# Laying the last half batches and the routing tail of an attention and expert kernel anew

**Profile.** How to read it: one execution, slowest core, us unless ns; L and a number is a source line. 1 busy time by engine, 2 the same in 40 slices (tenths; PEclk the granted TensorE clock), 3 DMA queues, 4 the chain that set the end, 5 groups by cost and what they waited for, 6 DMA issues and landing times. The chain is left out here.

```text
span 1125.7 us, 20490 instructions
## 1 busy us (share of the span) xinstructions
PE 986.2 (88%) x5994; PEld 569.8 (51%) x5995; DVE 780.4 (69%) x2460; ACT 570.7 (51%) x938; POOL 436.4 (39%) x568
## 2 busy tenths in 40 slices
PE   4898999998999999999999877318999999999995
PEld 2454433333333333333332323317888888888884
DVE  3657688886898889988889854665555555555552
ACT  1454466664766667666576794434333333333331
POOL 1332232222225334253342445433555555555553
PEclk9999999998999999999999988558999999999998
DMA  4396295444257453664534407432444444444443
GB/s 152 123 231 159 95 156 89 68 65 110 38 112 142 61 131 73 112 142 64 136 65 151 178 27 250 198 111 52 80 80 79 83 80 82 80 81 80 81 78 51
DMA packets 85692, 118.96 MB, mean 106 GB/s; under 512 B 16017, under 2 KB 60566, under 8 KB 83958
## 3 DMA queue, kind: packets, MB, share of 16 engines
q1 hardware_dynamic: 68918, 91.03, 35.0%
q0 software_dynamic: 16704, 27.08, 13.6%
HBM read 77.02 MB, written 39.53 MB: 104 GB/s over the span
## 5 line engine op out<-in xcount | busy, mean ns | idle before, releaser
L808 ACT ACTIVATE att_prob<-att_ps 128x384 f32<-128x384 f32 (+2 forms) x384 | 303.0, 812 | 169.5 <-PE att_ps L729 166.9
L609 PE MATMUL att_ps<-att_ks,att_qs 96*128 96x512 bf16 (+3 forms) x768 | 247.3, 334 | 31.8 <-DVE att_negmax L1126 17.9
L1124 DVE CUSTOM_DVE_ANT_0 att_masked<-att_ps,mask 128x128 bf16<-128x128 f32 (+3 forms) x512 | 236.2, 482 | 17.2 <-PE att_ps L609 16.3
L729 PE MATMUL att_ps<-att_qs,att_ks 98*128 98x512 bf16 (+3 forms) x768 | 238.9, 333 | 10.0 <-ACT att_prob L808 8.2
L1002 POOL TENSOR_SCALAR_AFFINE_SELECT att_prob<-att_prob 128x256 f32<-128x256 f32 x256 | 109.2, 427 | 333.7 <-ACT att_prob L808 332.3
L609 PEld LDWEIGHTS att_ps<-att_ks,att_qs 96*128 96x128 bf16 x768 | 75.1, 98 | 248.2 <-issue 65.7
L1126 DVE TENSOR_REDUCE att_negmax<-att_ps 128x1 f32<-128x512 f32 x256 | 175.5, 686 | 28.6 <-PE att_ps L609 24.2
L706 PE MATMUL att_ps<-att_prob,att_vs 128*32 128x512 f32 (+3 forms) x1536 | 168.5, 512 | 1.4 <-POOL att_prob L1002 1.1
L1736 POOL DMA_INDIRECT exp_gb<-batch_gates,exp_batch x71 | 70.0, 986 | 164.2 <-DVE exp_y L1753 90.7
L1727 POOL DMA_INDIRECT out<-exp_y,exp_token x71 | 112.6, 1586 | 28.9 <-issue 21.4
L1770 DVE TENSOR_TENSOR exp_h<-exp_h,exp_ps 128x512 f32<-128x512 f32 x71 | 48.9, 688 | 104.9 <-PE exp_ps L1649 104.9
(11 more groups left out here) (193 smaller groups left out, 1505.0 us busy)
## 6 DMA issues: line engine op xcount, KB each, us to landing
att_qs<-q_parts SPq DMA_DIRECT2D x96, 128.0 KB, 4.6
att_ks<-k_parts SPq DMA_DIRECT2D x96, 128.0 KB, 7.2
exp_x<-x_by_expert SPq DMA_DIRECT2D x71, 129.0 KB, 2.1
wu<-in_wu SPq DMA_DIRECT2D x8, 1024.0 KB, 7.5
q_parts<-prj_parts SPq DMA_DIRECT2D x16, 384.0 KB, 2.5
k_parts<-prj_parts SPq DMA_DIRECT2D x16, 384.0 KB, 2.6
prj_x<-in_x SPq DMA_DIRECT2D x8, 512.0 KB, 5.3
rte_x<-in_x SPq DMA_DIRECT2D x8, 512.0 KB, 5.0
```

The source lines that it names most:

```text
L609: return nc.tensor.matmul(ps[:, bank, 0:n], qs[g][0:PRODUCTS * DH, head, qt * P:(qt + 1) * P], ks[g][0:PRODUCTS * DH, head, k0:k0 + n], st ...
L729: ins = nc.tensor.matmul(ps[:, bank, at:at + width], ks[g][0:ROWS, head, kt * P:(kt + 1) * P], qs[g][0:ROWS, head, q0:q0 + width], start=T ...
L808: nc.scalar.activation(prob[s % 2][:, head, 0:n], ps[:, ST + 2 * (c % 2):ST + 2 * (c % 2) + 2, :].rearrange("p a n -> p (a n)")[:, 0:n], A ...
L1124: return nc.vector.tensor_tensor_reduce(masked[v][:, 0:n], ps[:, bank, 0:n], keep["mask"][:, BLK - n:], -1.0, -MASKED, ALU.add, ALU.min, out)
```

**Starting point.**

| what | us |
|---|---|
| median of 3 runs | 1128.76 |
| lowest and highest run | 1126.45 to 1130.81 |
| the profiled execution, its own time | 1127.69 |
| its span in the trace | 1125.7 |
| last attention matmul starts | 684.81 |
| first expert load is issued | 751.93 |

**Task.**

```python
h = _layernorm(x) * (1 + ca) + sa
x = x + ga * attention(h, wq, wk, wv, wo)          # causal softmax, heads joined, then wo
h = _layernorm(x) * (1 + cb) + sb
xn = rms_norm(h, norm_scale)
scores = xn @ w_router.T
scores_topk, idx = top_k(scores, 2); weights = softmax(scores_topk)
up = xn @ w_up[expert].T; u, gate = split(up, 2)   # for both chosen experts
down = (u * silu(gate)) @ w_down[expert].T
x = x + gb * (sum(down * weights) + h)
```

**Change tried.** Half batch 5 starts 8 steps earlier, and its scatters come at step 50 of it and not 66. In every half batch the projection comes one step later, the transposes two steps later, and what follows them one step later. Half batch 6 now does its division at steps 16 and 19 of the last group, its projection on TensorE at steps 22 and 23, and its addition of x there as well; the sums of the last group are inverted by VectorE straight from the output tile for both halves, and fetched from there. Of the up weights' high halves ScalarE makes four in the loop, not eight, and VectorE makes two of its own; up weights are loaded in another order. In the end stage the order on VectorE, ScalarE and GpSimd is new (squares before transposes, GpSimd's powers ahead of the scatters, the products of both halves earlier), the tile table is worked out with fewer dependent operations, and four more low halves stand at its very end.

```diff
 def first_step(h):
 
-    return STEPS * (2 * h + 3) + 14
+    return STEPS * (2 * h + 3) + 14 - 8 * (h == INSIDE - 1)
 
...
-OP_AT, XT_AT, SC_AT, RK_AT = (16, 18), (32, 34), 38, 42
-AFTER = [("op", 6, 0), ("op", 6, 1), ("op", 7, 0), ("op", 7, 1), ("xt", 6, 0), ("xt", 6, 1), ("sc", 6), ("rk", 6),
+OP_AT, XT_AT, SC_AT, RK_AT = (17, 19), (34, 36), 39, 43
+LAST_OP = STEPS - 2
+AFTER = [("op", 7, 0), ("op", 7, 1), ("xt", 6, 0), ("xt", 6, 1), ("sc", 6), ("rk", 6),
          ("xt", 7, 0), ("xt", 7, 1), ("sc", 7), ("rk", 7)]
 
...
         order += [("sc", h)] if rel == SC_AT else []
         order += [("rk", h)] if rel == RK_AT else []
-    return order
+    return order + ([("op", INSIDE, c - LAST_OP)] if i == GROUPS - 1 and c >= LAST_OP else [])
 
...
         FIRST_BANKS = [6, 7]
-        SPLIT_ORDER = (0, 1, 2, 3, 6, 7, 4, 5)
+        SPLIT_ORDER = (0, 1, 2, 3, 7, 6, 4, 5)
...
+            def last_recips():
+
+                heads, cols = H - HPG, H * BLK // P
+                parts = heads * BLK // cols
+                for u in range(2):
+                    sp.wait_ge(o_stored[u], FREE + 16 * OUTS * (GROUPS - 1))
+                    sp.dma_start(sums_end[0:parts, u], dram["sums"][B - 1, u, 0:heads].rearrange("h (a s) -> (h a) s", s=cols)).then_inc(rt["sums_in"], 16)
+                sp.wait_ge(rt["recip_ready"], INSIDE + 1)
+                for u in range(2):
+                    sp.dma_start(dram["recips"][B - 1, u, 0:heads].rearrange("h (a s) -> (h a) s", s=cols), sums_end[0:parts, u]).then_inc(
+                        rt["recip_stored"], 16)
+                sp.wait_ge(rt["recip_stored"], 16 * (INSIDE + 2))
+                sp.wait_ge(rt["chosen_ready"], INSIDE)
+                sp.wait_ge(rt["ms_ready"], 2 * INSIDE)
+                for u in range(2):
+                    load_rc(INSIDE + u, heads)
+
+            def load_last_rows(h, recips):
+
+                sp.wait_ge(rt["last_recip_ready"], h - INSIDE + 1)
+                for head in range(HPG):
+                    at = (HPG + head) * DH
+                    sp.dma_start(rc(h)[at:at + DH, 1, :], recips[2 * DH * head + DH:2 * DH * (head + 1), :]).then_inc(
+                        last_rc_in[h - INSIDE], 16)
...
             def body(b, g, nxt):
                 i = G * b + g
-                h = (i - 3) // 2 if i % 2 and i >= 3 else None
+                h = (i - 3) // 2 if i % 2 and 3 <= i < GROUPS - 1 else None
                 if i == GROUPS - 1:
-                    sp.wait_ge(o_stored[1], FREE + 16 * OUTS * i)
-                    load_sums(INSIDE + 1, INSIDE, 12)
-                    sp.wait_ge(rt["ms_ready"], 2 * INSIDE)
-                    return_recips(INSIDE + 1, INSIDE, 12)
+                    last_recips()
+                    load_x(INSIDE)
+                if h == INSIDE - 1:
+                    begin_half(h)
+                    return_recips(h)
                 store_out(g, b, 0)
                 if i % G == 1:
                     load_gate_row(i // G)
-                if h is not None:
+                if i == GROUPS - 1:
+                    load_last_rows(INSIDE, wo[:].rearrange("p c d -> p (c d)"))
+                    change_rows(INSIDE)
+                    load_x(INSIDE + 1)
...
-            for head in range(HPG):
-                at = (HPG + head) * DH
-                sp.dma_start(rc(INSIDE + 1)[at:at + DH, 1, :], out_sb[0][2 * DH * head + DH:2 * DH * (head + 1), :]).then_inc(rt["rc_in"], 16)
+            load_last_rows(INSIDE + 1, out_sb[0])
+            load_up(6)
             sp.wait_ge(rt["stats_ready"], 2 * INSIDE + 1)
             load_up(4)
             sp.wait_ge(rt["ot_ready"], 4 * B)
...
+                        take_squares(h, rel // 37)
+                    if rel == 45 or rel == 46:
+                        take_xn(h, rel - 45)
+                    if rel == 47:
                         take_ratio(h)
...
+                m = (STEPS * i + c - STEPS * (GROUPS - 2) - 19) // 2
+                if c % 2 and 0 <= m < 2 * KC:
                     up_high(m)
-                m = (STEPS * i + c - STEPS * (GROUPS - 1) - 5) // 2
-                if c % 2 and 0 <= m < 2 * KC:
-                    if m == 0:
-                        act.wait_ge(pv_done[1], FREE + NU // 2 * (GROUPS - 1))
-                    up_high(2 * KC + m)
...
+                up_high(m)
             act.wait_ge(pv_done[0], FREE + NU // 2 * GROUPS)
-            for m in range(4 * KC, 6 * KC):
+            for m in range(4 * KC, 5 * KC):
                 up_high(m)
             for part in range(2):
                 take_z(a, part)
+            for part in range(2):
+                take_squares(a, part)
             for kc in range(KC):
                 take_transposed(a, kc)
-            for part in range(2):
-                take_squares(a, part)
             for part in range(2):
                 take_z(b, part)
...
+                up_high(m)
             act.wait_ge(rt["base_ready"], 4 * B)
             for m in range(6 * KC, 8 * KC):
                 if m == 7 * KC:
...
                 for h, rel in halves_at(i, c):
-                    if 66 <= rel < 66 + 2 * NB:
-                        scatter(h, rel - 66)
+                    start = 50 if h == INSIDE - 1 else 66
+                    if start <= rel < start + 2 * NB:
+                        scatter(h, rel - start)
                 for h, rel in halves_at(i, c):
...
+                    if rel == 43:
                         take_rrms(h)
-                if i % G == G - 1 and c == 10:
+                if i % G == G - 1 and c == (7 if i == GROUPS - 1 else 10):
                     weigh_out(i // G)
 
...
             take_rstd(a)
-            for m in range(5, 2 * NB):
-                scatter(a - 1, m)
-            pl.wait_ge(rt["rc_in"], 16 * (KC * 2 * B + HPG))
+            pl.wait_ge(last_rc_in[1], 16 * HPG)
             nc.gpsimd.iota(tile[:], pattern=[[1, TILES]], base=0, channel_multiplier=0,
                            allow_small_or_imprecise_dtypes=True).then_inc(rt["tile_ready"], 1)
+            take_rrms(a)
             take_rstd(b)
-            take_rrms(a)
...
+            def recips_of_group(qb, out):
+
+                dve.wait_ge(o_used, FREE + 2 * (GROUPS - 1) + qb + 1)
+                if qb:
+                    dve.wait_ge(o_stored[0], FREE + 16 * OUTS * GROUPS)
+                else:
+                    dve.wait_ge(rt["wog_ready"], B)
+                nc.vector.reciprocal(out, out_sb[qb][:]).then_inc(rt["last_recip_ready"], 1)
 
...
+            def up_both(m):
 
                 e, kc = SPLIT_ORDER[m // KC], m % KC
-                dve.wait_ge(rt["wh_ready"], m + 1)
+                nc.vector.tensor_scalar(halved["wuh"][:, e, kc], w["u"][:, e, kc], scol[:, kc:kc + 1], None, ALU.mult).then_inc(rt["wh_own"], 1)
+                dve.wait_ge(rt["wh_own"], kc + 1)
                 nc.vector.scalar_tensor_tensor(halved["wul"][:, e, kc], w["u"][:, e, kc], scol[:, kc:kc + 1],
                                                halved["wuh"][:, e, kc].bitcast(F32), ALU.mult, ALU.subtract).then_inc(rt["wl_ready"], 1)
...
                         divide(h, rel - 14)
                     if rel == OP_AT[0] or rel == OP_AT[1]:
                         add_x(h, rel // OP_AT[1])
-                    if rel == 19 or rel == 20:
-                        take_stats(h, rel - 19)
-                    if rel == 21:
+                    if rel == 20 or rel == 21:
...
-                    if rel == 28 or rel == 30:
-                        modulate(h, (rel - 28) // 2, 0)
                     if rel == 29 or rel == 31:
-                        modulate(h, (rel - 29) // 2, 1)
+                        modulate(h, (rel - 29) // 2, 0)
...
                         columns(h)
-                if i == GROUPS - 1 and c == 7:
-                    take_recips(INSIDE + 1, INSIDE, 12)
-                m = (STEPS * i + c - STEPS * (GROUPS - 2) - 19) // 2
-                if c % 2 and 0 <= m < 2 * KC:
-                    up_low(m)
-                m = (STEPS * i + c - STEPS * (GROUPS - 1) - 8) // 2
-                if c % 2 == 0 and 0 <= m < 2 * KC:
-                    up_low(2 * KC + m)
+                if i == GROUPS - 1:
+                    if c in (1, 3, 5, 7):
+                        up_low(c // 2)
+                    if c == 6:
+                        take_last_recips()
+                    if c == 9 or c == 10:
+                        if c == 9:
+                            dve.wait_ge(pv_done[1], FREE + NU // 2 * (GROUPS - 1))
+                            dve.wait_ge(rt["w_in"], 16 * E // 2)
+                        up_both(2 * KC + c - 9)
+                    if c == 12:
+                        recips_of_group(0, wo[:].rearrange("p c d -> p (c d)"))
+                    if c == 16 or c == 19:
+                        divide(INSIDE, c // 19)
+                    if c >= LAST_OP:
+                        add_x(INSIDE, c - LAST_OP)
 
             variance(0, 0, 0)
...
@@ -1470,56 +1516,50 @@
```

(147 more changed lines are left out.)

50 lines of the change are left out of this document (24 added, 26 removed).

**After the run.** Change in run time: +0.49%.

The changed kernel took 1136.11 us in the median of 20 runs (1126.95 to 1142.56); the kernel before, 1129.99 us in the median of 20 (1126.45 to 1132.26). The ratio is 1.0049, 95% interval 1.0033 to 1.0065: slower. Its profiled execution took 1137.19 us, its span is 1135.2 us, 9.5 us over the one of before, so the trace shows somewhat more than the median's difference. Its own runs spread over 15.6 us, those of before over 5.8 us, and the longer ones have the lower mean granted clock: 0.954 in the run of 1126.95 us, 0.940 in that of 1142.56 us.

A forecast was written before the change was run, and what follows sets the result against it. It took TensorE in the attention loop and the end stage's chain through GpSimd's scatters and VectorE's last splits as bounds. Loop 3.5 us and end stage 3.5 us, together 7 to 8.5 off 1128.8, gave 1121 us, range 1113 to 1128.

The forecast's parts named there:

- the 8.5 us that it also names: Whole kernel: upper end of the total gain forecast, 7 to 8.5 us off 1128.8 us.
- TensorE's 3.3 us ahead of projections and 3.6 us ahead of transposes: Attention loop, earlier half batches: TensorE's idle time, of which later steps should give back about half, 3.5 us.
- a cost of 1 us: Attention loop: half batch 5, moved into steps where VectorE still works the ring, may cost 1 us.
- 3.5 us of work less 4.6 us of high halves off ScalarE: Last group: half batch 6's projection adds perhaps 3.5 us at steps 22 and 23; four ScalarE high halves, 4.6 us, go.
- a net gain of 1 us for the last group: Last group: ScalarE's high halves removed against half batch 6's projection added, net 1 us.
- 3.5 us were forecast: End stage: gain of 3.5 us in sum, with projection and wait for half batch 6's reciprocals off the chain.
- the first scatter move with the minus-mean of half batch 6: End stage: minus-mean comes about 4 us sooner, and the first scatter, at 719.46, moves with it by some 3.5 us.
- The rival that the prediction named: Half batch 5's waits grow 4 us, late projection adds 3.5 us, VectorE's end eats the rest: about 1130 us; no separate chance.

**Why the prediction was wrong.**

It forecast 1121 us, 8 us faster; the kernel took 1136.11 us and became 0.49% slower (0.33% to 0.65%). The terms it adds up come to 7.0 us; the 8.5 us that it also names has no term behind it.

**The main cause: the shifts in every half batch.** The projection of each half batch stands one step later, its transposes two. The prediction counted TensorE's 3.3 us ahead of projections and 3.6 us ahead of transposes as time that a later place would give back by half, 3.5 us. That step failed, in sign and not in size only. With only the shifts added to the old kernel it took 1.0088 of the time before (1.0073 to 1.0103), about 10 us more; with only the shifts taken out of the changed kernel it took 0.9991 (0.9978 to 1.0004), 6.5 us less than with them. No other single part costs as much: the two late parts below (half batch 5 early, and half batch 6's projection in the last group) gave back about 3 us each when undone alone, but 7.8 us when undone together, which also takes the loss away. So they are a second cause of like size, which the forecast priced at next to nothing. About the shifts two things were read wrongly.

First, a later place did not shorten the waits, it moved them. VectorE is busy 61 of every 70 us there with the reductions of the ring, the three banks in which row maxima are found. Over the ten groups from the second half of group 3 to the first of 13 the waits ahead of projections, transposes and the router's matmuls fell from 6.3 to 2.9 us, those of the ring's score matmuls for VectorE rose from 15.1 to 17.9, and all its waits that the profile lists sum to 21.6 us before and 21.8 us after. In the eight traces of this document the sums are 21.6 to 22.0 us without the shifts and 19.0 to 21.8 with them. Besides, the row of 3.3 us ahead of the projections is marked "issue": the profile shows nothing that ended those waits, so nothing said that a later place would end them.

Second, the kernels with the shifts lose more granted clock. The router's 16 matmuls of 8 columns, in each half batch, now stand one step on, and TensorE waits just ahead of them. Timeline of TensorE, after the change and then before, at half batch 4:

```profile
589.68 2.29 PE L699 MATMUL att_ps<-rte_wr,rca 128*128 128x8 f32 x16 [0.27 <-DVE att_negmax_far L1144]
591.89 1.94 PE L729 MATMUL att_ps<-att_prob,att_vs 128*32 128x512 f32 x8
593.76 0.50 PE L632 MATMUL att_ps<-att_ks,att_qs 96*128 96x384 bf16 x1
```

```profile
588.99 1.90 PE L676 MATMUL att_ps<-rte_wr,rca 128*128 128x8 f32 x16
590.74 0.22 PE L609 MATMUL att_ps<-att_ks,att_qs 96*128 96x128 bf16 x1
590.80 0.27 PE L729 MATMUL att_ps<-att_qs,att_ks 98*128 98x256 bf16 x1
590.91 0.27 PE L609 MATMUL att_ps<-att_ks,att_qs 96*128 96x256 bf16 x1
591.02 0.22 PE L729 MATMUL att_ps<-att_qs,att_ks 98*128 98x128 bf16 x1
591.17 1.06 PE L706 MATMUL att_ps<-att_prob,att_vs 128*32 128x512 f32 x8
```

And the stretches there, with the granted clock as the last figure but two (the two behind it are the share and rate of transfers), after and then before:

```profile
590.00:591.00 1.00, 1.00 (x11) 1.00 (x10) 0.18 (x2) 0.67 (x2) 0.64 (x2) 1.00 0.28 64
591.00:592.00 1.00, 1.00 (x10) 0.97 (x13) 0.00 (x0) 0.00 (x0) 0.14 (x1) 0.57 0.26 57
592.00:595.00 3.00, 3.00 (x13) 0.79 (x14) 1.75 (x16) 0.00 (x0) 0.00 (x0) 0.50 0.15 35
595.00:598.00 3.00, 3.00 (x15) 0.79 (x13) 2.28 (x10) 0.98 (x2) 1.78 (x4) 0.51 1.01 338
```

```profile
588.00:591.00 3.00, 3.00 (x31) 2.42 (x31) 2.03 (x6) 2.21 (x4) 1.22 (x3) 1.00 0.00 0
591.00:594.00 3.00, 2.98 (x27) 0.87 (x25) 2.93 (x22) 1.38 (x3) 0.81 (x2) 1.00 0.24 51
```

After the change TensorE waits 0.27 us and runs the narrow matmuls; the granted clock falls from 1.00 to 0.50 at about 591.1, while they run, and stays there to 598; the eight matmuls of 512 columns behind them take 1.94 us against 1.06. These are the two levels, 2.4 and 1.2 GHz. The Trainium skill, "TensorE: Matmul & The Clock Gate", section "What's actually happening", says that the gate has just these two states and that it is activity that releases the throttle; the trace agrees as to the two states, with 1.00 and 0.50 in whole stretches.

This half batch is one of those that differ. At half batch 1 the clock of the kernel before falls too, behind the same matmuls and with no wait ahead of them:

```profile
378.78 1.90 PE L676 MATMUL att_ps<-rte_wr,rca 128*128 128x8 f32 x16
...
380.96 1.93 PE L706 MATMUL att_ps<-att_prob,att_vs 128*32 128x512 f32 x8
```

```profile
380.00:381.00 1.00, 1.00 (x15) 0.83 (x16) 0.17 (x3) 0.00 (x0) 0.52 (x2) 1.00 0.24 49
381.00:382.00 1.00, 1.00 (x9) 0.15 (x8) 0.96 (x14) 0.49 (x1) 0.38 (x1) 0.51 0.32 72
```

In the ten groups the eight traces show 26 falls, and 24 of them begin within 4 us of the start of a half batch's router matmuls. All five kernels with the shifts have the wait of 0.26 or 0.27 us ahead of these matmuls in each of the half batches 0 to 4, and a fall follows in 17 of the 25; none of the three kernels with the old steps has it in any, and a fall follows in 7 of the 15. Falls of 7 us, twice as long as the others, came 7 times, all with the wait, in three of the five kernels.

How much clock was lost is read from the eight traces, from the second half of group 3 to the first of group 13, by summing one minus the granted clock over stretches of 1 us:

| kernel | shifts | stretch, us | clock lost, us | stretch less clock |
|---|---|---|---|---|
| before | no | 329.0 | 3.4 | 325.6 |
| before with late reciprocals of half batch 0 | no | 329.5 | 3.4 | 326.1 |
| changed, shifts out | no | 330.1 | 5.1 | 325.0 |
| before with shifts alone | yes | 332.6 | 6.8 | 325.8 |
| changed | yes | 335.5 | 8.5 | 327.0 |
| changed, projection of half batch 6 back | yes | 338.7 | 13.6 | 325.1 |
| changed, half batch 5 back | yes | 335.3 | 10.2 | 325.1 |
| changed, both back | yes | 329.8 | 5.1 | 324.7 |

The mean is 329.5 us without the shifts and 334.4 us with them, 4.9 us apart, and the clock lost is 4.0 against 8.8 us. Less the clock, they are 325.6 and 325.7 us. So in these ten groups the cost of the shifts is, as far as single traces tell, nearly all granted clock. The traces do scatter: the one of the changed kernel with both late parts back has the shifts and lies, with 5.1 us lost, beside those without them. It also fits the wide spread of the changed kernel's runs, as the falls come in some half batches and not in others. That the wait ahead of the router's matmuls brings the falls is not shown: they come without it too, 17 of 25 against 7 of 15 is few to go by, and the wait was not tried by itself, nor were the projection's one step and the transposes' two tried apart. Why the shifts lose clock stays open.

All timed executions say how much it is. Taking span times one minus the mean granted clock as the clock lost, an estimate, the changed kernel lost 59.6 us in the mean of 20 and 54.9 us in the mean of 12 with the shifts taken out: 4.7 of the 8.3 us between their mean spans. With the shifts alone on the old kernel it is 62.5 us in the mean of 6 against 55.5 us in the mean of 29 of the old one, 7.0 of 9.9. So clock is well over half of the cost, and the rest is not clock. By the traces that rest lies in groups 13 to 15. From the first half of 13 to the first of 15 the three kernels without the shifts take 67.3 to 67.7 us, the five with them 70.1 to 73.6; the clock lost there is 3.4 us in each of the three and 3.4 to 6.8 in the five. The kernel with the shifts alone shows there one wait of 3.1 us of TensorE for GpSimd that the one before does not have; more was not taken apart.

**Half batch 5 early.** The prediction gave its early start a cost of 1 us, for steps in which VectorE still works the ring. With it back at its old start and its scatters behind the loop, the changed kernel came to 1.0023 (1.0007 to 1.0039), 2.9 us less. The start itself is 0.8 us of that by the traces, from the first half of group 13 to the first of 15 (70.1 against 70.9 us), so that term held. What was overlooked is larger: the change puts its eight scatters on GpSimd in the last group, where GpSimd also makes the causal cuts, in program order. The timeline of GpSimd after the change:

```profile
673.77 1.54 POOL L1075 DMA_INDIRECT x_by_expert<-rte_xn,rte_pos  x1 [1.49 <-issue]
...
684.96 0.96 POOL L1075 DMA_INDIRECT x_by_expert<-rte_xn,rte_pos  x1 [0.30 <-issue]
685.94 2.64 POOL L1025 TENSOR_SCALAR_AFFINE_SELECT att_prob<-att_prob 128x256 f32<-128x256 f32 x6
```

The scatters hold GpSimd from 673.77 to 685.92 us, six cuts then come at once, and TensorE waits 4.51 us for them, up to 687.55, with the clock at half from 686.5 to 693.5. With half batch 5 back, the stretch between the last two output copies went from 22.7 to 18.6 us. The sum priced nothing for the scatters where they went.

**Half batch 6's projection in the last two steps.** The prediction took 3.5 us of work less 4.6 us of high halves off ScalarE, and left a net gain of 1 us for the last group. With the projection put back the kernel came to 1.0018 (0.9998 to 1.0038), 3.5 us less. The work was 3.73 and 1.95 us, not 3.5, as the first half ran at the lower clock. The high halves that left ScalarE did not give back 4.6 us: between the output copies of the second half of group 14 and the first of 15, the changed kernel took 10.2 us and the one before 11.3, and the other traces scatter from 10.0 to 14.1 us with these halves gone, 11.5 and 12.6 with them in place. The two late parts together cost 7.8 us: without both, the kernel was at 0.998 (0.9964 to 0.9996).

**The end stage.** 3.5 us were forecast; the stage, from the copy of the last output to the first expert load, went from 66.2 to 63.3 us in the profiled runs. But two further traces of the old end stage show 64.4 and 64.8 us, and one more of the changed one (the changed kernel without the shifts) 64.3: the gain is about 1 us in the mean, 0.1 to 2.9 between single traces. The forecast let the first scatter move with the minus-mean of half batch 6, and that step failed. The minus-mean stands 8.5 us behind the last output copy in both traces of the changed end stage, not 13.0 to 14.8 as in the three of the old; the first scatter stands 31.2 and 31.3 us behind it, not 31.6 to 33.7. ScalarE takes half batch 6's ratio, which comes ahead of the scatters, 20.7 us behind the minus-mean, not 16.8, and the last 3.96 us before it are a wait for VectorE. Nor did taking the projection out of this stage shorten it: put back behind the loop, the stage took 62.4 us.

**What was not in the sum at all** is the largest gain: the reciprocals of half batch 0 taken at its step 6 and not 3, a line of the change that the diff above does not show. Alone on the kernel before this one constant gives 0.9954 (0.994 to 0.9968), 5.2 us. The trace of before showed it: VectorE waited 4.12 us, up to 258.71, for a transfer of the sums that was issued at 256.90 us. So 2.3 us of the wait passed before the issue and 1.8 us behind it. The Trainium skill, "DMA: Bandwidth & Descriptors", section "Anatomy of one DMA — SWDGE (gpsimd) path", puts the fixed part of a transfer that GpSimd issues at about 2.0 us; here, on SyncE's queue, 1.8 us was seen from issue to use.

The account in ratios: late reciprocals -0.0046, shifts +0.0058 (taken out of the changed kernel) to +0.0088 (alone), late parts +0.0069, and the rest, the new end stage among it, the balance to +0.0049, -0.003 to -0.006; the balance was not measured by itself. The rival that the prediction named gave 4 us to half batch 5 and 3.5 us to the late projection, and the two measured 7.8 us together. The projection's 3.5 us is the size measured. The 4 us of half batch 5 were right in size by luck: they were put down to the ring in the steps where it now starts, and what showed was its scatters ahead of the causal cuts. Had the shifts been free, the kernel would have stood level with the one before (0.9991), not 8 us ahead.

**What to carry to other kernels.**

A wait that stands ahead of an instruction may belong to whoever sets the pace, not to the place where it shows; before a shift is credited with it, ask which wait the next ring slot will meet. In a loop where TensorE is nearly always busy, compare the clock lost as well as the waits: here the waits summed to the same and the clock did not. One trace does not tell it, as the loss comes in some executions of a half batch and not in others. Work moved off the end goes somewhere, and an in-order engine that also feeds the inner loop, GpSimd's cuts here, is a bad place; and one long wait in an early group, 4 us at one spot, was worth more here than the whole new end stage.

**What the runs showed of the hardware.**

In the ten groups from the second half of group 3 to the first of 13, 24 of 26 falls of the granted clock from 1.00 to 0.50 began within 4 us of the start of 16 float32 matmuls of 8 columns, through which TensorE shows as busy; 7 of the 24 came with no wait ahead of these matmuls. The five programs with the shifts ran 4.9 us longer there in the mean than the three without, with sums of TensorE's waits no longer (19.0 to 21.8 us against 21.6 to 22.0), and the granted clock accounts for 4.8 of it. These five differ next to nothing there and lost between 5.1 and 13.6 us of clock; the runs of the changed kernel spread over 15.6 us with mean clocks of 0.940 to 0.954. Eight row scatters in a row held GpSimd for 12.15 us, 0.96 to 1.68 us each.
